# A filler matmul of 256 columns ahead of each group's aggregation on TensorE

**Profiler page.** How to read it: one execution, slowest core, us unless ns; L and a number is a source line. 1 busy time by engine, 2 the same in 40 slices (tenths; PEclk the granted TensorE clock), 3 DMA queues, 4 the chain that set the end, 5 groups by cost and what they waited for, 6 DMA issues and landing times.

```text
span 2206.6 us, 42977 instructions
## 1 busy us (share of the span) xinstructions
PE 1817.3 (82%) x10485; PEld 1252.4 (57%) x10640; DVE 1503.5 (68%) x5566; ACT 421.5 (19%) x844; POOL 1592.5 (72%) x1673
## 2 busy tenths in 40 slices
PE   5699899898888788888857878888888887888887
PEld 3366666566555555655625656555555555555566
DVE  6478888777777777777625666666657666666675
ACT  2222111111111111111111112212212122222221
POOL 7767777777777777777167777777777777777770
PEclk9899999989999999999678898999989999999995
DMA  9889998888888888888356676666666666676761
GB/s 309 253 261 282 284 283 277 255 254 254 259 255 259 249 258 253 251 262 259 107 163 191 187 203 198 189 199 193 198 197 193 196 199 193 198 195 197 197 188 30
DMA packets 349640, 486.90 MB, mean 221 GB/s; under 512 B 114316, under 2 KB 215220, under 8 KB 349550
## 3 DMA queue, kind: packets, MB, share of 16 engines
q1 hardware_dynamic: 236515, 248.47, 37.5%
q0 software_dynamic: 78848, 214.02, 33.5%
q10 hardware_dynamic: 34203, 23.55, 3.6%
HBM read 407.95 MB, written 81.38 MB: 222 GB/s over the span
## 4 chain that ended last, share of the span: by engine, by line
POOL 56%; issue 19%; PE 14%; DVE 4%; DMA 4%; ACTq 1%; POOLq 1%; ACT 0%; DVEq 0%; SPq 0%
POOL xsrc L512 56%; PE pair L754 4%; PE bSC L743 3%; PE pair L715 3%; DMA xsrc<-h_table,idx_slot 1%; DMA proj<-xsrc 1%; PE pair L723 1%; DVE amat L1032 1%; ACTq L547 1%; DMA xsrc<-x_table,idx_slot 1%; PE pair L718 1%; PE pair L727 0%; POOLq L509 0%; DVE h L1148 0%; PE bX L808 0%
## 5 line engine op out<-in xcount | busy, mean ns | idle before, releaser
L512 POOL DMA_INDIRECT xsrc<-h_table,idx_slot x832 | 793.4, 954 | 304.5 <-issue 250.7
L512 POOL DMA_INDIRECT xsrc<-x_table,idx_slot x768 | 734.1, 956 | 238.4 <-issue 228.9
L618 ACT ACTIVATE zc<-pair 128x512 f32<-128x512 f32 x416 | 248.4, 597 | 1589.7 <-PE pair L727 1014.8
L723 PEld LDWEIGHTS pair<-ident,xsrc 128*128 128x128 f32 x1600 | 196.7, 150 | 541.8 <-DMA xsrc<-h_table,idx_slot 280.6
L715 PE MATMUL pair<-edge_in,wts 128*128 128x512 f32 x832 | 487.6, 669 | 19.6 <-DMA window<-proj 19.2
L743 PE MATMUL bSC<-fT,attn_at 128*32 128x128 f32 x3328 | 477.7, 291 | 16.2 <-issue 2.1
L754 PEld LDWEIGHTS pair<-amat,xsrc 128*128 128x128 f32 x3328 | 443.4, 205 | 60.5 <-issue 49.9
L723 PE MATMUL pair<-ident,xsrc 128*128 128x128 f32 x1600 | 273.3, 297 | 247.6 <-DMA xsrc<-h_table,idx_slot 160.2
L754 PE MATMUL pair<-amat,xsrc 128*128 128x42 f32 x3328 | 474.8, 297 | 1.0 <-DVE amat L1032 1.0
L1145 DVE TENSOR_TENSOR fT<-pair,zc 128x512 f32<-128x512 f32 x416 | 285.4, 686 | 264.4 <-ACT zc L618 263.5
L1032 DVE TENSOR_SCALAR amat<-iota_row,relc,wcol 128x42 f32<-128x42 f32 x1664 | 403.6, 325 | 15.2
(11 more groups left out here) (144 smaller groups left out, 1231.8 us busy)
## 6 DMA issues: line engine op xcount, KB each, us to landing
edge_in<-eT SPq DMA_DIRECT2D x208, 256.0 KB
rel_bc<-relrow_g SPq DMA_DIRECT2D x416, 128.0 KB
h1T<-h SPq DMA_DIRECT2D x208, 256.0 KB
edge_in<-h1T SPq DMA_DIRECT2D x208, 256.0 KB
window<-proj SPq DMA_DIRECT2D x416, 32.0 KB
xsrc<-h_table,idx_slot POOLq DMA_INDIRECT x832
xsrc<-x_table,idx_slot POOLq DMA_INDIRECT x768
hx<-xT SPq DMA_DIRECT2D x48, 121.0 KB
```

The lines of the kernel that those rows point to most:

```text
L512: pool.indirect_dma_start(xsrc[b][:, i, 0:width], None, table, bass.IndirectOffsetOnAxis(ap=idx_slot[b][:, i:i + 1], axis=0)).then_inc(L.g ...
L618: nc.scalar.mul(zc[s][:, :], bZ[s][:, :], SLOPE).then_inc(L.z_scaled, 1)
L723: mm(bZ[s][:, i * P:i * P + P], xsrc[b][:, g * TG + i, P:2 * P], ident[:, :], start=False, stop=False, is_transpose=True, skip_group_check ...
```

**Timings so far.**

| what | value |
|---|---|
| median of three runs (lowest to highest) | 2202.34 us (2201.53 to 2203.15) |
| the profiled execution, its span | 2208.32 us, 2206.6 us |
| mean granted TensorE clock, of full speed | 0.919 |
| busy: TensorE, weight loads | 1817.3 us (82%), 1252.4 us (57%) |
| busy: VectorE, ScalarE, GpSimd | 1503.5 us (68%), 421.5 us (19%), 1592.5 us (72%) |
| chain of waits, by engine | GpSimd 56%, issue 19%, TensorE 14%, VectorE 4%, DMA 4% |

**Reference program.**

```python
def _egat_conv(x, e, src, dst, W_ni, W_nj, W_fij, W_node, attn):
    f = (x @ W_ni.T)[src] + (x @ W_nj.T)[dst] + e @ W_fij.T
    f = leaky_relu(f, negative_slope=0.2)
    score = f @ attn
    m = segment_max(score, dst); a = exp(score - m[dst])
    a = a / segment_sum(a, dst)[dst]
    return segment_sum((x @ W_node.T)[src] * a[:, None], dst), f

h0, h1 = _egat_conv(x, e, src, dst, W1...)
h0 = relu(h0) + x;  h1 = relu(h1) + e
h0b, _ = _egat_conv(h0, h1, src, dst, W2...)
out = layernorm(x + (h0b + x))
```

**Patch.** Before each group's aggregation one more matmul is run: the identity times two of the weight matrices (256 columns, float32), into columns 256 to 511 of the `bAG` of this group. Nothing reads those columns. It is issued after the wait for the sums that free this `bAG`, which now comes first, and before the wait for the weighted one-hot. `narrow` is the branch that these inputs take.

```diff
                 def partial(k, g, b):
                     n, s = k * GC + g, g % 2
+                    above(pe, L.num_added, n - 1)
+                    if narrow:
+                        mm(bAG[s][:, 2 * P:4 * P], ident[:, :], wts[:, 0:2, :], start=True, stop=True)
                     pe.wait_ge(L.a_made, n + 1)
-                    above(pe, L.num_added, n - 1)
                     for i in range(TG):
                         rows = xsrc[b][:, g * TG + i, 0:P]
```

**Estimate beforehand.** GpSimd's gathers were taken to bound most of the span, TensorE at half clock the two ends; 5 us saved per end, 10 us for both, less some 2 us elsewhere, gave 2194 us, 8 times in 10 between 2183 and 2217 us.

**Effect.** New time over old: 1.0043, so close to no change.

The kernel became slower: 2211.21 us (median of nine runs, 2208.08 to 2219.15) against 2202.40 us for the kernel before (ten runs beside it, 2199.05 to 2206.47). The ratio is 1.0043, with a 95% interval of 1.003 to 1.0057, so about 9 us are lost. The profiled execution took 2215.97 us, its span 2214.1 us.

The account below looks back on a forecast made before the run.

Parts of the forecast that it names:

- The middle: Long steady part of a layer: GpSimd's gathers bound it, the filler fits TensorE's 0.81 us slack per group, no change.
- the catching up after the start of layer one: After layer one starts: catching up may cost 1 to 3 us with the filler.
- The step that failed: Two ends of a layer: the wide filler raises TensorE's clock from half, so an aggregation falls from 1.69 to 0.85 us.
- The price of the rise: Ends at restored clock: aggregation 0.85 us plus filler at most 0.55 us, 1.4 us; saves 5 us per end.
- The other side: Both ends: clock stays at half, filler adds 0.98 us to ten groups each, about 2222 us; chance of slower 0.26.

**Why the prediction was wrong.**

I had forecast 2194 us, 8 us less than before, and held a gain for likelier than a loss (0.52 against 0.26). The kernel took 2211.21 us, 9 us more than before: inside the range I gave, 2183 to 2217 us, but on the wrong side.

**The main cause.** The change costs 9 us because of 26 of its 416 fillers: those ahead of the 13 aggregations that follow the last gather of each layer. There TensorE sets the pace at half its clock. A turn, one aggregation, took 1.69 us; with its filler of 0.99 us it takes 2.55 us, and in the profile of the changed kernel the clock does not rise for it. The stretch from the softmax's last products to the last sum grew from 19.89 to 26.70 us in layer one and from 18.46 to 25.28 us in layer two. With the filler taken out of these two ends alone the kernel took 2203.13 us (ratio to before 1.0001, 0.9991 to 1.001); with it in these ends alone it took 2212.38 us (1.0052, 1.0032 to 1.0073), against 2211.21 us for the whole change. The other part of the edit, the exchanged order of two waits, is not the cause: with it alone the kernel took 2202.16 us (0.9996, 0.9986 to 1.0006).

**The middle, right.** I had said that GpSimd's gathers, one per 1.255 us, bound the long middle, and that a filler fits into the 0.81 us per group for which TensorE is idle. It did: 240 gathers in 300 us, 239 before. But it hardly used that time. The fillers took about 40 us of the 300, while TensorE's busy time went only from 252 to 260 us; the clock rose from 0.93 to 0.99, and the other products got shorter. Nor was the idle time all a wait for rows, as I had read it: 38.5 of 48.3 us were, 0.64 us per group, and 7.5 us were waits for the softmax. The forecast of no cost there was right, and partly by a saving that I had not counted on. That the catching up after the start of layer one would cost 1 to 3 us was not borne out: GpSimd's waits for TensorE were 9.1 us in all, 12.0 us before.

**The step that failed.** The gain needed the wide filler to raise the clock in the ends. I held that for the likelier, with the reason that the stages with wide matmuls have the full clock. It did not happen: in the profile of the changed kernel the clock stood at 0.50 from 1080 to 1104 us and from 2180 to 2204 us, with TensorE busy in all of both. The reason was a correlation over stages: the profile showed that wide work and the full clock occur together, and nothing in it showed the clock coming back from half by a mixture of one 256-column matmul and four short aggregating products with their weight loads. Of the four ends with this filler that were traced, two with the whole change and two with the fillers in the ends alone, the clock came back in one. The direction of the forecast hung on this one step. Why the clock stays down in such an end, and comes back in another, stays open.

The Trainium skill, page "TensorE: Matmul & The Clock Gate", section "What's actually happening", says that the clock has two states, that the throttled one is the default, and that activity releases it. The traces agree on the two levels, 0.50 and 1.00 in the short stretches; that 24.00 us of 24 with TensorE busy by its records stayed at 0.50 is a row which this rule alone does not lead one to expect, and the measurement decides.

**The price of the rise, right by the turn, not shown by the end.** I had put a turn with the clock restored at 1.4 us and the gain at 5 us per end. In the one end where the clock came back, some 13 us before that end was over, a turn took 1.33 us. The end as a whole was 4.2 us shorter than before, but that is not this gain: its stretch from the softmax to the last sum took 20.31 us, 0.4 us more than without a filler, because the first fillers had been paid at half the clock. The full clock behind the last sum saved 1.6 us; the rest lay ahead of the stretch (1.5 us) and in a store that took 2.19 instead of 3.72 us, as it did in the changed kernel at half the clock. No end at the full clock throughout was measured, so the 5 us stay untested.

**The other side, mis-sized.** I had put the case in which the clock stays at half at 2222 us, from ten fillers of 0.98 us in each end. The filler's size was right (0.99 us). But nine lie in the stretch that TensorE bounds, and some 2 us of their 8.8 us were made up for by a wait for VectorE's weights that went and by shorter aggregations: 6.8 us per stretch, 13.6 us for both. In the profile both ends together grew by 11.4 us, 1.5 us less than they would have without the shorter store; the medians differ by 8.8 us. That last difference is not resolved: outside the two ends the span varies by 6 us from profile to profile, and whether the clock came back in an end of the untraced runs isn't known.

**A wider filler did not save it.** With 512 columns in the ends alone the kernel took 2216.28 us (four runs). In the one that was traced, 2211.64 us, the clock came back in both ends: each filler took 1.85 us until then, and with the clock restored a turn took 0.93 + 0.82 = 1.75 us, as much as the 1.69 us of a turn at half the clock without a filler.

**What to carry to other kernels.**

Work added to raise TensorE's clock pays only if three things hold in the same stretch: TensorE sets the pace there, the clock really rises, and rises early, and the faster work plus the filler is shorter than the slow work alone. Here the long middle had the better clock (0.962 over the span, 0.919 before) and no use for it, and the ends had the use and mostly not the clock. Where it rose in the second half of an end (256 columns), the stretch came out at 20.31 us against 19.89 us without any filler. Look at the granted clock in the stretch that sets the end, not at its mean, and try the filler in that stretch alone first.

**What the runs showed of the hardware.**

The clock did not follow TensorE's busy time, which here is the time that its matmul records cover. In the end of layer one of the changed kernel it fell while TensorE waited for the softmax on VectorE, and it stayed down when TensorE was busy without a break again. Busy time by stretch:

```profile
1068.00:1070.00 2.00, 1.50 (x13) 1.34 (x12) 1.84 (x12) 0.00 (x0) 0.00 (x0) 1.00 0.86 165
1070.00:1072.00 2.00, 0.77 (x7) 0.65 (x6) 1.90 (x9) 0.40 (x2) 0.00 (x0) 0.76 0.84 254
1072.00:1074.00 2.00, 0.76 (x3) 0.61 (x4) 1.42 (x8) 0.00 (x0) 0.00 (x0) 0.50 0.96 346
...
1085.00:1095.00 10.00, 10.00 (x38) 9.02 (x37) 3.36 (x15) 1.42 (x4) 0.00 (x0) 0.50 0.10 23
```

The same program text in the two ends of one execution had it both ways: with 256 columns in the ends alone it came back in the end of layer one, within 2 us behind the wide slab products (256 columns, 1.71 us of them in the chain at half the clock), which the end of layer two does not have, and not in the latter. That those products made the difference is not shown: the whole change has them at the same place, and the clock stayed down. With the fillers taken out of the ends alone the clock came back behind them too, for some 3 us (0.90 of full speed from 1089 to 1090 us, 1.00 from 1090 to 1092 us), and was at half again from 1093 us; in the two kernels without any filler it did not. With 512 columns it came back ahead of the slab products in layer one, and also in layer two. What decides between these cases stays open.

The last store of layer one's rows took 3.72, 3.68 and 3.64 us in the three kernels that run no filler in the ends, and 2.21, 2.19 and 2.16 us in the three that do. Why is not shown.
